# One tap of a depthwise convolution split between ScalarE and GpSimd, in an eight-core Mamba and mixture-of-experts tower

## The edit

The second tap (k = 1) of chunk 1 is split: ScalarE multiplies the shifted PSUM columns by the weight into a new tile `tap`, and GpSimd adds `tap` to `acc`. VectorE does nine conv operations in each layer where it did ten, and their order is new: all four of chunk 0 first, then those of chunks 2 and 1 in turn. ScalarE's new multiply stands between its first products of chunk 1 and chunk 2. GpSimd's add is its first operation of each layer.

```diff
-CONV_ORDER = ((0, 0), (1, 0), (2, 0), (1, 1), (3, 0), (2, 1), (1, 2), (3, 1), (2, 2), (3, 2))
+CONV_ORDER = ((0, 0), (1, 0), (2, 0), (3, 0), (1, 2), (2, 1), (3, 1), (2, 2), (3, 2))
+CONV_POOL = 1
...
+        tap = sb("tap", [128, NTOK])
...
                     act.activation(acc[:, c, :], xin_bank[c][:, 0:NTOK], ACT.Identity,
                                    scale=sm_sb[:, l, c, SM_CONVW + 3:SM_CONVW + 4],
                                    bias=sm_sb[:, l, c, SM_CONVB:SM_CONVB + 1]).then_inc(conv_act, 1)
+                    if c == CONV_POOL:
+                        if l > 0:
+                            act.wait_ge(conv_pool, l)
+                        act.activation(seqs(tap[:, :])[:, :, 1:T], seqs(xin_bank[c][:, 0:NTOK])[:, :, 0:T - 1], ACT.Copy,
+                                       scale=sm_sb[:, l, c, SM_CONVW + 2:SM_CONVW + 3]).then_inc(tap_done, 1)
...
-                        act.wait_ge(conv[3], C * l + c + 1)
+                        act.wait_ge(conv[3], C * l + [j for q, j in CONV_ORDER if q == 3].index(c) + 1)
...
+                        elif c == CONV_POOL and k == 2:
+                            dve.wait_ge(conv_pool, l + 1)
+                        elif k == 2:
+                            dve.wait_ge(conv[1], (C - 1) * l + (c > CONV_POOL) + 1)
                         else:
-                            dve.wait_ge(conv[k - 1], C * l + c + 1)
+                            dve.wait_ge(conv[2], C * l + [j for q, j in CONV_ORDER if q == 2].index(c) + 1)
...
+                def conv_tap(l):
+
+                    pool.wait_ge(conv_act, len(CONV_ACT) * l + CONV_ACT.index(CONV_POOL) + 1)
+                    pool.wait_ge(tap_done, l + 1)
+                    av = seqs(acc[:, CONV_POOL, :])[:, :, 1:T]
+                    pool.tensor_tensor(av, av, seqs(tap[:, :])[:, :, 1:T], ALU.add).then_inc(conv_pool, 1)
...
                 for l in range(LAYERS):
+                    conv_tap(l)
                     res_bias(l)
```

More of the change, by code:

```diff
@@ L275, in tower_program @@
         conv = [sem(f"conv{k}") for k in range(KCONV)]
-        conv_act = sem("conv_act")
+        conv_act, tap_done = sem("conv_act"), sem("tap_done")
+        conv_pool = sem("conv_pool")
         xc_done, z_done, xd_done = sem("xc_done"), sem("z_done"), sem("xd_done")
```

## The program it belongs to

```python
h = patches @ W.T + b                       # (32, 16, 192)
for l in range(4):                          # four Mamba layers
    xin, z = split(x @ inw.T)               # 384 channels each
    xp = pad(xin, 3 zeros before the first token)
    xc = convb
    for k in range(4):                      # depthwise causal convolution, 4 taps
        xc = xc + xp[:, k:k+T, :] * convw[:, k]
    xc = silu(xc)
    dt, Bs, Cs = split(xc @ xpw.T);  dt = softplus(dt @ dtw.T + dtb)
    h_t = exp(dt*A) * h_(t-1) + dt*xc*B     # scan over the 16 tokens, 16 states
    y = (sum_n h*C + xc*Dp) * silu(z)
    x = layernorm(y @ outw.T)*g + b + x
h = layernorm(h + x);  h = layernorm(h + top-2-of-8 expert FFN(h))
```

## The kernel as it stood

| | before |
|---|---|
| median of 3 runs | 121.25 us (120.93 to 121.69) |
| the profiled execution's own time | 120.72 us |
| its span, slowest core | 118.6 us (cores 117.5 to 118.6) |
| busy: PE, PEld, DVE, ACT, POOL | 106.1, 80.2, 80.8, 70.3, 52.3 us |
| granted TensorE clock | 0.999 (0.997 to 1.000 over the cores) |
| chain that ended last, by engine | PE 45%, issue 15%, POOL 12%, DVE 10%, DMA 8%, ACT 7% |
| the conv taps (L860) in that chain | 5% |

### Profiler output for the unedited kernel

One profiled execution on the slowest core, in us unless ns is written; L12 is line 12 of the kernel. 1 busy time (PEld: TensorE's weight loads), 2 busy tenths in 40 slices (PEclk: granted clock), 3 DMA queues, 4 the chain that ended last, 5 costly groups with the idle time before them and its releaser, 6 DMA issues.

```text
span 118.6 us, 2621 instructions; the slowest of 8 cores (117.5 to 118.6 us)
## 1 busy us (share of the span) xinstructions
PE 106.1 (89%) x911; PEld 80.2 (68%) x911; DVE 80.8 (68%) x221; ACT 70.3 (59%) x190; POOL 52.3 (44%) x71
## 2 busy tenths in 40 slices
PE   6999978998997898999889889898999989999960
PEld 2359857975885787687678749687886424747820
DVE  5827879964658996484999647399955689644131
ACT  0454789923779990567999065899804654428010
POOL 5002299974129983414998742599800000000000
PEclk9999999999999999999999999999999999999999
DMA  2888799300029399999999999999600000000000
GB/s 35 259 194 224 172 259 248 89 0 3 0 61 266 68 207 212 219 287 257 287 301 252 271 265 228 247 252 238 189 12 0 6 0 0 0 6 0 0 0 17
DMA packets 8068, 16.70 MB, mean 141 GB/s; under 512 B 1948, under 2 KB 4440, under 8 KB 8056
## 3 DMA queue, kind: packets, MB, share of 16 engines
q1 hardware_dynamic: 7112, 16.19, 55.2%
q10 hardware_dynamic: 944, 0.35, 1.4%
HBM read 16.49 MB, written 0.05 MB: 139 GB/s over the span
## 4 chain that ended last, share of the span: by engine, by line
PE 45%; issue 15%; POOL 12%; DVE 10%; DMA 8%; ACT 7%; ACTq 0%; POOLq 0%; DVEq 0%
PE psY L486 20%; PE psY L645 7%; DVE acc L860 5%; POOL dtA L1145 4%; DMA pat_sb<-in_patches_dram 4%; DMA selc<-in_sel_dram 4%; PE psO L495 4%; POOL hs L1154 3%; POOL Bd L1137 3%; PE psC L381 2%; POOL xd L1181 2%; ACT dA L729 2%; ACT Cb L735 2%; PE psC L620 1%; PE psZ L636 1%
## 5 line engine op out<-in xcount | busy, mean ns | idle before, releaser
L486 PE MATMUL psY<-hs,ident 128*128 128x192 f32 x128 | 23.2, 334 | 1.7 <-POOL hs L1154 1.6
L486 PEld LDWEIGHTS psY<-hs,ident 128*128 128x128 f32 x128 | 20.4, 189 | 4.0 <-POOL hs L1154 3.6
L1154 POOL TENSOR_TENSOR hs<-hs,Cb 128x384 f32<-128x384 f32 x20 | 19.5, 994 | 1.4 <-DVE hs L908 1.4
L723 ACT ACTIVATE dA<-dt,na_sb 128x60 f32<-128x60 f32 x72 | 17.7, 329 | 0.0
L1145 POOL TENSOR_TENSOR dtA<-dt,na_sb 128x384 f32<-128x384 f32 x20 | 16.7, 862 | 0.3
L743 ACT ACTIVATE squares<-psO 64x192 f32<-64x192 f32 x4 | 1.3, 324 | 16.2 <-PE psO L495 12.0
L729 ACT ACTIVATE dA<-dtA 128x360 f32<-128x360 f32 x20 | 10.0, 502 | 0.4
L552 PE MATMUL psY<-zeros 128*128 128x512 bf16 x22 | 8.2, 505 | 1.0 <-DVE zeros L976 1.0
L645 PE MATMUL psY<-wo_sb,hs 128*64 128x192 f32 x96 | 8.5, 329 | 0.0
L814 ACT ACTIVATE dA<-hb 128x384 f32<-128x384 f32 x8 | 4.2, 524 | 6.2 <-DVE hb L1054 6.1
L908 DVE TENSOR_TENSOR_SCAN hs<-dA,psX 128x384 f32<-128x384 f32 x8 | 7.5, 940 | 0.0
(11 more groups left out here) (182 smaller groups left out, 241.3 us busy)
## 6 DMA issues: line engine op xcount, KB each, us to landing
wo_sb<-in_wo_dram SPq DMA_DIRECT2D x8, 576.0 KB, 16.7
wia_sb<-in_wi_dram SPq DMA_DIRECT2D x8, 288.0 KB, 14.5
inw_sb<-in_in_w_dram SPq DMA_DIRECT2D x3, 576.0 KB, 6.3
bi_sb<-in_bi_dram SPq DMA_DIRECT2D x2, 768.0 KB
wib_sb<-in_wi_dram SPq DMA_DIRECT2D x16, 96.0 KB, 14.7
outw_sb<-in_out_w_dram SPq DMA_DIRECT2D x4, 288.0 KB, 3.7
xpw_sb<-in_xp_w_dram SPq DMA_DIRECT2D x4, 192.0 KB
wia_sb<-in_wi_dram SPq DMA_DIRECT2D x8, 96.0 KB, 14.5
```

Of the source, the lines that this page charges most:

```text
L486: mm = pe.matmul(y_in, ident[:, :], by_state(unit(hs, i), i)[:, :, n, :], start=False, stop=last, skip_group_check=True)
L723: a = act.activation(seqs(by_state(unit(dA, i), i)[:, c, n, :])[:, :, 1:T], seqs(dt[:, c, :])[:, :, 1:T], ACT.Exp, scale=na_sb[:, l, c, U0 ...
L1154: pool.tensor_tensor(by_state(unit(hs, i), i), by_state(unit(hs, i), i), Cb[:, U0[i]:U0[i] + n, :].unsqueeze(1).to_broadcast([128, C, n, N ...
```

## Measured

Run time went up by 0.86%.

The changed kernel takes 122.34 us (121.90 to 122.88, 6 runs) against 121.32 us (120.93 to 121.69, 6 runs) for the kernel before: ratio 1.0086, 95% interval 1.006 to 1.0113, that is 1.04 us more (0.73 to 1.37) by the ratio. It is slower, by 0.9%; the forecast had it lose 1.4 us.

What follows compares the result with a forecast made beforehand. The convolution bounds each layer, through when VectorE's last tap ends; the tail ends about 0.35 us later per layer, 1.4 us over four layers, giving 122.6 us, range 121.7 to 123.5.

Steps and rivals of the forecast that it cites:

- The tail: VectorE's last five conv taps, from chunk 2's second: 1.23 us with two dependent steps, where the kernel before needs 0.93.
- its 0.12 us for each dependent step: VectorE's conv taps: independent ones start 0.18 us apart, one needing the tap right before it 0.30 us later.
- chunk 0's earlier end buys nothing: X-projection: chunk 0's matmul waits for the gate matmuls anyway, and the last chunk decides.
- the start of the tail: ScalarE's two multiplies, about 0.3 us each, from 52.28 and 52.58; chunk 2's ends 52.98, its VectorE tap starts near 53.02.
- GpSimd's way round: GpSimd's add, 0.3 us, starts near 52.75 and ends near 53.05, just in time for (2,1) at 53.20.

## Looking back

### Why the prediction was right, and where its steps were off

**The main cause, shown.** The change slows the kernel (122.34 us against 121.32) because its new order of VectorE's taps ends in two pairs in which the second operation needs the one right in front of it. (The tail is these last five taps, from chunk 2's second on.) Such an operation starts 0.30 us after the other; an independent one starts 0.18 to 0.19 us after. With chunk 1's fourth and chunk 2's third tap exchanged in the changed kernel, and nothing else, all five last taps start 0.18 to 0.19 us apart, the convolution stage falls from 2.65 to 2.38 us, and the kernel takes 120.94 us (ratio 0.9955 to the kernel before). With such an order put into the kernel before, which has nothing of the change's work on ScalarE and GpSimd, the stage rises from 2.38 to 2.58 us and the kernel takes 122.30 us (1.0083). So the order makes 0.21 of the 0.26 us that each of the layers 1 to 3 loses; the other 0.05 us come with ScalarE's added multiply, which makes chunk 2's first product end later. The prediction named this cause, and its 0.12 us for each dependent step held.

**What bounds the kernel there.** The forecast took VectorE's taps to be on the path that sets the end in each layer, so that the end of the last tap counts. That held: of the stage's 0.26 us (0.24 in layer 0) nothing was won back, since the time from the last tap to the squares of the out-projection stayed at 15.23 us in layers 1 and 2. The forecast also said that chunk 0's earlier end buys nothing, as its matmul waits for TensorE's gate projection. That held too: in layer 2 of the changed kernel ScalarE's silu of chunk 0 ended at 53.79 us, and the x-projection's matmuls start at 54.25, where the gate's are just running out (54.41).

**The tail.** Forecast 1.23 us from chunk 2's second tap to the end of the last tap, where the kernel before took 0.93; measured 54.87 - 53.60 = 1.27.

**The step that was off: the start of the tail.** The forecast had ScalarE spend about 0.3 us of its time on each of its two multiplies, chunk 2's product end 1.46 us after VectorE's first operation, and the tail start at 1.50. Measured in layer 2: 1.35 and 1.38. The added multiply starts 0.30 us after the product in front of it (52.67, 52.97), but the next product starts only 0.19 us behind it (53.16). ScalarE gives way some 0.1 us before an operation ends, and an operation that takes 0.30 us holds it 0.2. So chunk 2's product started 0.94 us after VectorE's first operation, where it had started 0.89 before. The forecast also left out that ScalarE had a wait there. In the kernel before its two products started 0.44 us apart (51.97, 52.41), where the added multiply starts only 0.30 us behind a like product; and TensorE's projection of chunk 2 (`psX`) ended at 52.38, 0.03 us ahead of the second:

```profile
51.77 0.61 PE L381 MATMUL psX<-xT,inw_sb 96*128 96x128 f32 x4
```

So the added multiply fell for the most part into a wait for TensorE. The tail started 0.12 us earlier than forecast and lasted 0.04 us longer, and a layer lost 0.26 us where 0.35 were forecast. The Trainium skill, "ScalarE: Activation LUTs", section "What ACT_TABLE_LOAD costs", gives about 93 ns for each operand that is a column of scales or biases, and about 93 ns by which operations in a row overlap. The trace agrees: 0.40 us with scale and bias columns, 0.30 with a scale column alone, and starts 0.30 and 0.19 us apart.

**GpSimd's way round.** GpSimd's add was forecast to start 1.23 us after VectorE's first operation, to take 0.3 us and to be just in time; measured 1.19 us and 0.31 us. The tap that waits for it started 0.20 us after the one before it, 0.02 late. With both added operations in the kernel before, in its old order and on data that nobody reads, the stage stayed at 2.38 us and the kernel took 121.08 us (0.9970): in that order they cost nothing. In the new order, in which the tail waits for chunk 2's product, the multiply's 0.05 us count.

**Where the removed operation's time went.** VectorE has one operation less, 0.18 us, in each layer, yet with the better order the stage is the old 2.38 us. Of the 0.18 us, 0.12 went ahead of the tail already, since chunk 0's last tap now stands right behind the one that it needs. The rest became a wait: in layer 2 VectorE could go on at 53.40 us, 0.18 us after chunk 0's last tap started, and waits until 53.60 for ScalarE's product of chunk 2. And chunk 1's third tap, which ran ahead of this product before, now stands behind it, as it waits for GpSimd. The tail starts 0.07 us earlier (1.38 against 1.45) and has five operations where it had four. Nor does the better order gain from the removed operation: its 120.94 us owe their lead to layer 0 (below). From the first conv operation to the end of VectorE's last it took 105.61 us, and the old order with all ten taps and the added operations on idle data took 105.47.

**What the forecast didn't have.** 0.30 us came back in layer 0. In the kernel before, ScalarE started the squares there 0.40 us after the out-projection, elsewhere 0.1. The changed kernel doesn't have this delay. Nor has the kernel before with ScalarE's added multiply alone, on idle data (squares 0.10 us after the out-projection); with GpSimd's add alone it is there (0.40). Why ScalarE started late there stays open. From the first conv operation to the end of VectorE's last operation the sum is thus 0.24 + 3 x 0.26 - 0.30 = 0.72 us, and the traces of core 7 have 106.47 - 105.76 = 0.71. The measured times say 1.04, 0.73 to 1.37.

The 0.3 us between lie with the slowest core, whose time is the metric. Averaged over all eight cores the span rose from 118.5 us (19 executions) to 119.3 (6), 0.8 us; the slowest core stood 0.8 us above that average before and 1.1 us after. In five of the six executions of the changed kernel the slowest core was one with a mean granted clock of 0.978 or 0.979, at 120.3 to 121.0 us; none of the 152 core spans of the kernel before has a clock under 0.989. There are traces only of the sixth, so it isn't shown at which point these cores had the lower clock, nor whether the change has a part in it. What such a core can look like is shown by one core of the kernel with GpSimd's add alone: its clock was at half speed from 8 to 10 us, behind a wait of 1.93 us for weights, and its first conv operation came at 12.98 us, with nothing edited ahead of it. Over the cores of the kernel before that operation came at 9.4 to 10.5 us, of the changed one at 9.9 to 11.2 us, in one profile each.

Two steps were off in the same direction (0.09 us too much for each layer, 0.30 us not foreseen): the forecast's 1.4 us should have been 0.7. The 0.3 us of the slowest core, which it didn't have either, brought the measured time back towards it, 122.34 us where 122.6 was forecast. That the size fits better than its parts is luck. The forecast also held a loss of over 1% (0.58) for likelier than one within 1% (0.38), and the loss was 0.9%.

### What to carry to other kernels

When operations are taken off an in-order engine, look at what is left in its last stretch: which operation needs the one right in front of it, and what the first of them waits for. Here an order with one dependent pair more cost 0.21 us in a layer, more than the 0.18 us that the removed operation could give, and exchanging two operations brought the loss back. Where an input arrives late, an operation less ahead of it only makes the wait longer.

### What the runs showed of the hardware

A VectorE operation on 52 to 60 columns that waits for the one right before it starts 0.30 us after it, an independent one 0.18 to 0.20. The Trainium skill, "VectorE: DVE Perf Modes", section "The DRAIN you can't avoid", has eight copies take the same time with a semaphore after each as with one at the end, and says that the semaphore costs nothing extra there. Here every tap waits for a semaphore, and one that comes from the operation right in front costs 0.12 us more than one that is already there. For these short operations the measurement decides.

In three of the seven kernels ScalarE began its squares of layer 0 0.40 us after the out-projection, in the four others 0.10, on all 8 cores of each. In the three, one transfer of instructions (queue 14, 0.01 MB) begins 0.65 to 0.98 us behind the squares; in the four it lies over 4 us ahead of them, and ScalarE's added multiply alone is enough to move it there. The Trainium skill, "Runtime: NRT & Kernel Launch", section "Instruction fetch mechanics", says that an engine's instructions come in blocks, the next fetched while the current one runs, and that crossing a block is mostly hidden. If the transfer marks such a crossing by ScalarE, it was not hidden here; but that the transfer is ScalarE's, and that the crossing costs the 0.30 us, is inferred from these coincidences and not seen in a row. The transfer itself comes too late to be what the squares waited for.
